# A graph-attention kernel: the adjacency mask dropped, the column sum's operand widened, the prologue reordered

## What was changed

VectorE no longer reads a mask: the same instruction takes the int32 adjacency tile as it landed and multiplies by it. ScalarE no longer makes masks; for the flag alone it squares every two tiles less one half, with an accumulated sum (`test_bits`). A buffer of the ring is free when both VectorE and ScalarE are done with it. The column sum's operand has 128 rows in place of 64. In the prologue TensorE gets dummy products (`keep_warm`), ScalarE evicts all of `h`, the running minimum is taken over three groups in place of four, and the order of several steps is another. In the first round ScalarE makes high features eight tiles ahead, the first four tiles go to other banks first, and the last two tiles, in place of four, are taken bank pair by bank pair.

```diff
-        mean_rows = sb("mean_rows", [64, D], fp16)
-        tiny = sb("tiny", [64, P], bf16)
+        mean_rows = sb("mean_rows", [P, D], fp16)
+        tiny = sb("tiny", [P, P], bf16)
...
-        RUN_GROUPS = G // 2
+        RUN_GROUPS = 3
...
-                sp.dma_start(ring[:, k, :], adjT[k]).then_inc(adj_in[k], 16)
-            with sp.Fori(1, S * T // R) as r:
-                for k in range(R):
-
-                    sp.wait_ge(mask_ready, r * R + (k - R + 1))
-                    sp.dma_start(ring[:, k, :], adjT[r * R + k]).then_inc(adj_in[k], 16)
+            for n in range(S * T):
+                if n >= R:
+
+                    sp.wait_ge(w_ready, n - R + 1)
+                    sp.wait_ge(bits_ready, (n - R) // 2 + 1)
+                sp.dma_start(ring[:, n % R, :], adjT[n]).then_inc(adj_in[n % R], 16)
             for half in range(2):

                 sp.wait_ge(last_res, 2 * half + 2)
...
+            nc.gpsimd.memset(tiny[:, :], TINY / 64)
             nc.gpsimd.memset(hs[:, :, H1:HW], 1.0).then_inc(consts_ready, 1)

...
+            def keep_warm(n):
+
+                for _ in range(n):
+                    nc.tensor.matmul(ps[:, 6, 0:P], tiny[:, :], tiny[:, :], start=True, stop=True)
+
             pe.wait_ge(w_in, 32)
             pe.wait_ge(a_in, 16)
             nc.tensor.matmul(ps[:, 7, 0:2], wT_sb[:, :], a_sb[:, :], start=True, stop=True).then_inc(wa_mm, 1)
+            pe.wait_ge(consts_ready, 1)
+            keep_warm(WARM_TURN[0])
             turn(0)
+            keep_warm(WARM_TURN[1])
...
+                if g == 1:
+                    keep_warm(WARM_TURN[2])
...

                 for quarter in range(4):
-                    for jb in range(T - LAST, T):
-                        products(s, first, jb, range(quarter * QB, (quarter + 1) * QB))
+                    for jb in range(T - (LAST0 if first else LAST), T):
+                        products(s, first, jb, range(quarter * QB, (quarter + 1) * QB), quarter == 3)
...
-            wait_h(pe, G - 1)
-            for jb in range(GB):
-                products(0, True, jb, range(0, HB))
-
+            pe.wait_ge(yT_ready, G)
+            for jb in range(GB0):
+                products(0, True, jb, EARLY_BANKS)
...
-            def sanitise(s, jb, first):
-
-                act.wait_ge(adj_in[jb % R], 16 * (s * (T // R) + (jb // R + 1)))
-                if not (first and jb < MR):
-
-                    act.wait_ge(w_ready, s * T + (jb - MR + 1))
-                if jb == T - 1:
-
-                    nc.scalar.activation(mask[:, jb % MR, 0:SH], ring[:, jb % R, 0:SH], ACT.Relu,
-                                         scale=LIFT).then_inc(mask_half, 1)
-                    nc.scalar.activation(mask[:, jb % MR, SH:SC], ring[:, jb % R, SH:SC], ACT.Relu,
-                                         scale=LIFT).then_inc(mask_ready, 1)
-                else:
-                    nc.scalar.activation(mask[:, jb % MR, :], ring[:, jb % R, :], ACT.Relu,
-                                         scale=LIFT).then_inc(mask_ready, 1)
+            def test_bits(s, pair, first):
+
+                for k in (2 * pair, 2 * pair + 1):
+                    act.wait_ge(adj_in[k % R], 16 * (s * (T // R) + (k // R + 1)))
+                if not (first and pair < 2):
+
+                    act.wait_ge(bits_ready, s * (T // 2) + (pair - 1))
+                k = 2 * pair % R
+                nc.scalar.activation(junk[:, pair % 2, :, :], ring[:, k:k + 2, :], ACT.Square, bias=-0.5,
+                                     accum_out=bits[:, bass.ds(s * (T // 2) + pair, 1)]).then_inc(bits_ready, 1)

...
             deviations(0)
-            act.wait_ge(w_in, 32)
-            nc.scalar.activation(square[:, :], wT_sb[:, :], ACT.Square, accum_out=norm2[:, :]).then_inc(norm_ready, 1)
...
-            sanitise(0, 0, True)
+            deviations(5)
             rectify(4)
-            deviations(5)
+            rectify(5)
             read_h(3)
-            rectify(5)
-            sanitise(0, 1, True)
-            read_h(4)
             rectify(6)
-            read_h(5)
+            rectify(7)

             act.wait_ge(bias_ready, 1)
...
-            def masks(s, first):
+            def rounds(s, first):
                 for jb in range(T):
-                    if not first or jb >= EARLY:
-                        sanitise(s, jb, first)
-                    if first and EARLY <= jb < T - 1:
-                        g_high(jb + 1)
+                    if jb % 2 == 1:
+                        test_bits(s, jb // 2, first)
+                    if first and jb + AHEAD < T:
+                        g_high(jb + AHEAD)
...
+            act.wait_ge(w_in, 32)
+            act.wait_ge(mean_mm, 1)
+            nc.scalar.activation(square[:, :], wT_sb[:, :], ACT.Square, accum_out=norm2[:, :]).then_inc(norm_ready, 1)
...
-                if jb < T - 1:
-
-                    dve.wait_ge(mask_ready, s * T + (jb + 1))
+                dve.wait_ge(adj_in[jb % R], 16 * (s * (T // R) + (jb // R + 1)))

...
                 else:
                     nc.vector.scalar_tensor_tensor(
                         w[:, jb % WR, :], cp[:, bass.ds(s * SC, SC)], cqp[:, jb, 1:2],
-                        mask[:, jb % MR, :], ALU.max, ALU.min).then_inc(w_ready, 1)
+                        ring[:, jb % R, :], ALU.max, ALU.mult).then_inc(w_ready, 1)
...
-            def read_h(g):
-
-                dve.wait_ge(h_mm, g + 1)
-                to, of = h_tiles(g)
-                nc.vector.tensor_copy(to, of).then_inc(h_dve, 1)
-
             weights(0, 0, True)
-            read_h(6)
+            weights(0, 1, True)
             g_low(0)
-            weights(0, 1, True)
             g_low(1)
+
+            weights(0, 2, True)
+            g_low(2)
...
             dve.wait_ge(mean_hi, 1)
-            nc.vector.scalar_tensor_tensor(mean_rows[32:64, 0:F], ps[32:64, 6, 0:F], MEAN, mean_rows[32:64, 0:F],
+            nc.vector.scalar_tensor_tensor(mean_rows[64:P, 0:F], ps[64:P, 4, 0:F], MEAN, mean_rows[64:P, 0:F],
                                            ALU.mult, ALU.subtract).then_inc(mean_ready, 1)
...
+            dve.wait_ge(bits_ready, S * T // 2)
+            nc.vector.reduce_max(ext[:, 2:3], bits[:, :], AX.X)
```

More of the change, by code:

```diff
@@ L67, in gat_kernel @@
     GB0 = 4
+    LOW_AT = 4
     LAST = 4
-    WARM = 24
-    EARLY = 4
+    LAST0 = 2
+    WARM = 30
+    WARM_TURN = (6, 14, 10)
+    AHEAD = 8
     COPY_AT, ELU_AT, ADD_AT, OUT_AT = 5, (9, 11, 13, 15), 2, 20
@@ L78, in gat_kernel @@
     SMAX = 3.75
+    BITS = 2 * SC * 0.25 + 0.5
     RUNNING = math.log(2.0)
@@ L114, in gat_kernel @@
         ext = sb("ext", [P, 3])
-        viol = sb("viol", [P, 6])
+        viol = sb("viol", [P, 7])
         flag = sb("flag", [P, 1], i32)
@@ L122, in gat_kernel @@
         ring = sb("ring", [P, R, SC], i32)
-        mask = sb("mask", [P, MR, SC], bf16)
+        junk = sb("junk", [P, 2, 2, SC], bf16)
+        bits = sb("bits", [P, S * T // 2])
         w = sb("w", [P, WR, SC])
@@ L206, in gat_kernel @@
         g_lo = sem("g_lo")
-        mask_ready = sem("mask_ready")
+        bits_ready = sem("bits_ready")
         w_ready = sem("w_ready")
-        mask_half = sem("mask_half")
         w_half = sem("w_half")
@@ L242, in gat_kernel @@
         DVE_TILES = [1, 1, 1, 1, 1, 1, 1, 3]
-        H_DVE = (6,)
-        H_ACT = tuple(g for g in range(G) if g not in H_DVE)
-        RUN_GROUPS = G // 2
+        RUN_GROUPS = 3
+        EARLY_BANKS, LATE_BANKS = (0, 1, 6, 7), ((2, 3), (4, 5))
         block = ctx.enter_context(nc.Block())
@@ L254, in h_tiles @@
         def h_tiles(g):
[L256 to L264, removed]
+            v = ps[:, 2 + 2 * (g % 2):4 + 2 * (g % 2), 0:2 * HC].rearrange("p b (k c) -> p b k c", k=2)
+            return hs[:, g * GT:(g + 1) * GT, 0:HC].rearrange("p (b k) c -> p b k c", k=2), v
         def chosen(eng):
@@ L294, in _ @@
             with sp.If(general == 1):
-                sp.wait_ge(mask_ready, S * T)
+                sp.wait_ge(w_ready, S * T)
+                sp.wait_ge(bits_ready, S * T // 2)
                 sp.dma_start(row_adj, adj_v[0]).then_inc(gen_adj, 16)
@@ L395, in _ @@
                 if g >= 2:
-                    wait_h(pe, g - 1)
+                    pe.wait_ge(h_act, g - 1)
+                if g == LOW_AT + 2:
+                    pe.wait_ge(bias_ready, 1)
                 for k in range(GT):
-                    last = nc.tensor.matmul(ps[:, 2 + 2 * (g % 2) + k // 2, (k % 2) * 256:(k % 2) * 256 + HC],
+                    last = nc.tensor.matmul(ps[:, 2 + 2 * (g % 2) + k // 2, (k % 2) * HC:(k % 2 + 1) * HC],
                                             yT[:, g % 2, k * P:(k + 1) * P], ww[:, :], start=True, stop=True)
                 last.then_inc(h_mm, 1)
+                if g == 1:
+                    keep_warm(WARM_TURN[2])
                 if g == 2:
@@ L405, in _, with products @@
                     c_wide(1)
-                if g == 5:
+                if g == LOW_AT:
```

(76 more changed lines are left out.)

17 lines of the change are left out of this document (5 added, 12 removed).

## The program it belongs to

```python
def _L0_gnn_ref(x, adj, W, a):            # x 4096x128, adj 4096x4096 int32 of 0 and 1
    h = x @ W                             # W 128x128
    s1 = h @ a[:F_out, 0]
    s2 = h @ a[F_out:, 0]
    e = leaky_relu(s1[:, None] + s2[None, :], negative_slope=0.2)
    scores = where(adj > 0, e, -9e15)
    attention = softmax(scores, axis=1)
    return elu(attention @ h)
h = maximum(layernorm(x, axis=-1), 0.0)
out = x + _L0_gnn_ref(h, adj, W, a)
```

## Where the time went without the edit

| what | value |
|---|---|
| median of 3 runs (lowest to highest) | 220.44 us (219.81 to 221.11) |
| the profiled execution: its time, its span | 221.06 us, 219.3 us |
| busy share of the span: TensorE, VectorE, ScalarE, GpSimd | 93%, 91%, 77%, 11% |
| VectorE's weight, 128x1024 (`w<-cp,cqp,mask`, L819): median of one | 1.277 us, first at 24.0 us |
| ScalarE's mask, 128x1024 and 128x512 (L561, L556): mean of one | 1.049 us, 0.614 us |
| VectorE's low features (L826), ScalarE's high features (L546): mean of one | 0.346 us, 0.392 us |
| VectorE's eviction of `h` (L833), ScalarE's (L536): mean of one | 0.7 us, 0.596 us |
| HBM traffic over the span | 333 GB/s |
| round to round (same instruction in rounds 2, 3, 4) | 77.73, 123.26, 168.75 us |

### Profiler output for the unedited kernel

The page is one execution under the profiler, slowest core; times in us unless marked ns, Lnnn a source line. Parts: engine busy times, 40 slices in busy tenths (PEclk is TensorE's granted clock), DMA queues, the critical chain, the costliest instruction groups (busy, mean ns, idle before and its releaser), DMA issues.

```text
span 219.3 us, 6188 instructions
## 1 busy us (share of the span) xinstructions
PE 204.2 (93%) x2215; PEld 178.4 (81%) x2215; DVE 199.6 (91%) x301; ACT 169.5 (77%) x275; POOL 24.4 (11%) x44
## 2 busy tenths in 40 slices
PE   6599969999999899999999999999999999999990
PEld 6488759888886789999877899998868999989680
DVE  2939899999999989999999699999996999999974
ACT  2349999999998199999881699998834999985042
POOL 1447011000000000004100000013000000050023
PEclk9859999999999999999999999999999999999997
DMA  6999999999999999999999999999999998011002
GB/s 161 372 418 422 415 419 421 422 418 417 421 416 418 415 412 391 385 345 392 383 419 418 368 332 395 343 360 401 406 412 420 291 413 321 0 51 45 0 1 100
DMA packets 20497, 73.25 MB, mean 334 GB/s; under 512 B 2420, under 2 KB 2688, under 8 KB 20352
## 3 DMA queue, kind: packets, MB, share of 16 engines
q1 hardware_dynamic: 19440, 69.74, 81.7%
q0 software_dynamic: 608, 3.16, 3.5%
q10 hardware_dynamic: 432, 0.13, 0.2%
HBM read 70.91 MB, written 2.11 MB: 333 GB/s over the span
## 4 chain that ended last, share of the span: by engine, by line
ACT 40%; PE 28%; issue 15%; DVE 11%; DMA 2%; POOL 1%; ACTq 0%; SPq 0%; DVEq 0%
ACT mask L561 25%; PE ps L430 15%; PE ps L433 9%; DVE w L819 7%; ACT gs L546 5%; ACT en L634 3%; ACT acc L636 3%; DMA xs<-in_x 2%; PE ps L398 2%; PE ps L432 2%; ACT hs L536 1%; ACT w L529 1%; PE ps L369 1%; POOL w L323 1%; DVE res L904 1%
## 5 line engine op out<-in xcount | busy, mean ns | idle before, releaser
L430 PE MATMUL ps<-gs,w 128*128 128x258 f16 x1024 | 176.5, 273 | 4.2 <-DVE gs L826 2.6
L433 PE MATMUL ps<-gs,w 128*128 128x129 f16 x1024 | 173.8, 220 | 0.0
L819 DVE SCALAR_TENSOR_TENSOR w<-cp,cqp,mask 128x1024 f32<-128x1024 bf16 (+1 forms) x124 | 158.0, 1327 | 1.0 <-ACT mask L561 0.6
L561 ACT ACTIVATE mask<-ring 128x1024 bf16<-128x1024 int32 x124 | 124.2, 1049 | 4.3 <-DVE w L819 2.4
L430 PEld LDWEIGHTS ps<-gs,w 128*128 128x128 f16 x1024 | 99.9, 98 | 21.0 <-DVE gs L826 6.2
L433 PEld LDWEIGHTS ps<-gs,w 128*128 128x128 f16 x1024 | 99.9, 98 | 2.1
L336 POOL TENSOR_TENSOR res<-en,xs 128x1024 f32<-128x1024 f32 x3 | 7.1, 2364 | 149.5 <-DVEq L879 149.5
L621 ACT COPY acc<-ps 128x516 f32<-128x516 f32 x6 | 3.5, 590 | 19.2 <-PE ps L433 19.2
L546 ACT ACTIVATE gs<-hs,vf 128x129 f16<-128x129 f32 x32 | 12.3, 392 | 0.0
L398 PE MATMUL ps<-ww,w 128*128 128x130 f32 x64 | 10.5, 317 | 1.0 <-ACT w L529 0.9
L323 POOL TENSOR_SCALAR w<-xs,rstd,shift 128x128 f32<-128x128 f32 x22 | 10.1, 472 | 10.3 <-DVE shift L716 9.1
(11 more groups left out here) (78 smaller groups left out, 76.4 us busy)
## 6 DMA issues: line engine op xcount, KB each, us to landing
ring<-in_adjT SPq DMA_DIRECT2D x128, 512.0 KB, 10.3
xs<-in_x SPq DMA_DIRECT2D x3, 512.0 KB, 6.4
cp<-c_scratch POOLq DMA_DIRECT2D x1, 1536.0 KB, 10.3
out<-res POOLq DMA_DIRECT2D x3, 512.0 KB, 7.6
xs<-in_x SPq DMA_DIRECT2D x2, 256.0 KB, 3.6
out<-res SPq DMA_DIRECT2D x2, 256.0 KB, 2.0
wT_sb<-in_wT ACTq DMA_DIRECT2D x1, 64.0 KB, 4.3
ww<-in_W ACTq DMA_DIRECT2D x1, 64.0 KB, 5.6
```

The lines of the kernel that those rows point to most:

```text
L430: nc.tensor.matmul(ps[:, i, 0:2 * D], hi, gs[:, jb, :], start=(jb == 0), stop=False)
L433: last = nc.tensor.matmul(ps[:, i, 0:D], lo, gs[:, jb, 0:D], start=False, stop=(jb == T - 1))
L561: nc.scalar.activation(mask[:, jb % MR, :], ring[:, jb % R, :], ACT.Relu, scale=LIFT).then_inc(mask_ready, 1)
L819: nc.vector.scalar_tensor_tensor(w[:, jb % WR, :], cp[:, bass.ds(s * SC, SC)], cqp[:, jb, 1:2], mask[:, jb % MR, :], ALU.max, ALU.min).the ...
```

## A guess before measuring

The prediction took TensorE to bound rounds two to four, with VectorE next and already setting the first round. It summed 220.4 - 5 (rounds two to four) - 0.7 (first round) - 2 (prologue) = 212.7 us, range 209 to 217 us.

## Timing with the edit

Change in run time: -2.6%.

The changed kernel takes 214.38 us (median of 4 runs, 213.71 to 215.92), the kernel before 220.39 us (4 runs, 219.81 to 221.11): a ratio of 0.9736, with a 95% interval of 0.9675 to 0.9797. The profiled execution took 214.69 us, its span is 213.0 us.

The account below looks back on a forecast made before the run.

Parts of the forecast that it names:

- TensorE sets rounds two to four: Rounds two to four: TensorE sets the pace; a round falls from 45.5 to 43.8 us, 5 us over three.
- VectorE's wait for the accumulators at the boundary: Round boundaries: part of VectorE's time not busy is this wait, which shrinks as TensorE lags less; no separate size.
- VectorE comes next: Rounds two to four: behind TensorE, VectorE is the next limit, busy 42.9 us of a round.
- 7 us less TensorE work: Column-sum products: 128 rows in place of 64 save 0.22 us on each of 32, 7 us of TensorE.
- The multiply by the int32 tile costs the same: VectorE's weight: multiplying by the int32 tile takes as long as with the 2-byte mask, 1.28 us.
- the forecast's way of ending slower: VectorE reads the int32 tile 10% slower, 0.13 us on 128 tiles: round 47 us, time about 226 us; slower 0.06.
- The masks' removal has no term in the rounds: Rounds: no gain credited for dropped masks; the prologue counts ScalarE losing four of 1.05 us each.
- The estimate of 1.95 us for a test: ScalarE: a test of two tiles, about 1.95 us, replaces two masks of 1.05 us, with no loss.
- The prologue, 2 us and 0.7 us for an eviction given up: Prologue: first weights some 2 us earlier; first round, VectorE's already: about 0.7 us from the eviction it gives up.
- The clock, which the forecast named first: Prologue: dummy products should lift TensorE's granted clock from 0.72, part of the some 2 us gained there.
- The forecast's 7.7 us: Whole kernel: 5 us in rounds two to four, 0.7 in the first round, 2 in the prologue.

## Review

### Why the forecast held, and which of its terms were off

The main cause of the 6.0 us is TensorE's column-sum product with 64 rows, which cost 0.27 us between pairs of 0.167 us and costs 0.06 us with 128 rows. A round is taken here from VectorE's last weight of one round to that of the next, and the tail is what follows the last of them. With the operand widened alone in the kernel before, rounds three and four took 43.83 us in place of 45.5 and the tail 11.2 in place of 12.6, together 4.7 us, and the time was 216.07 us; with the narrow operand put back in the changed kernel the rounds took 45.67 and 45.51 us, the tail 12.6, and the time was 218.66 us. All the rest of the change is thus worth about half a percent (ratio 0.9948, 0.9914 to 0.9981).

**TensorE sets rounds two to four: right for three and four, wrong for two.** The forecast gave 43.8 us for a round and 5 us for three; they measured 43.73, 44.20 and 43.82, and 4.0 us in all. In rounds three and four TensorE's lag is VectorE's wait for the accumulators at the boundary, as the forecast has it: 2.0 us each before, 0.4 us with the operand widened alone, 2.0 us again with the narrow operand put back. Round two had been 44.75 us, not 45.5, and the widened operand alone left it at 44.74, while TensorE's waits for VectorE in it grew from 1.0 to 2.3 us: the dear product was not on its path. Its gain of 1.0 us comes neither from the 128 rows alone nor from the masks' removal alone (44.74 as well); with 64 rows in the changed kernel it took 43.92. The gain is VectorE's wait at the boundary behind round one, 0.92 us before and none in the changed kernel, with either operand. That wait ends with ScalarE's second copy of the banks, which starts 2.67 us behind the first in the kernel before, 1.26 us in the changed kernel with 64 rows and about 0.5 us with 128. The changed kernel finishes the first round on two tiles in place of four; between the two halves of the banks this leaves TensorE 8 pairs of 0.167 us, 1.34 us, in place of 16, 2.67 us. So this step is the likely cause, but it was not tried alone.

**VectorE comes next: right.** The forecast had it busy 42.9 us of a round, and in round three it is busy 43.18 of 44.20 us. With the changed kernel's VectorE relieved of most of GpSimd's add, round two took 41.83 us but rounds three and four still 44.19 and 43.38, and 1.5 us reached the end: neither engine alone holds the changed kernel. Of the 7 us less TensorE work, of which the forecast let 5 through, 4.7 reached the end with the operand widened alone.

**The multiply by the int32 tile costs the same: right.** 1.277 us before and after, so the forecast's way of ending slower, a weight 10% longer, did not come.

**The masks' removal has no term in the rounds: right.** Done alone it left rounds two to four at 135.74 us to the hundredth. It made the kernel 0.4% slower; by the timelines one test of 1.9 us then stood ahead of an eviction in the prologue. The estimate of 1.95 us for a test is near: 1.895 us and an accumulator read of 0.186 us, overlapping in part.

**The prologue, 2 us and 0.7 us for an eviction given up: mis-sized, 1.1 us.** The first weight did start 2.6 us earlier. The step that failed is that this reaches the end of round one: in the new order VectorE waits 0.43 + 0.43 us for ScalarE's first features and 1.17 us for the column sum, which TensorE issued behind a fourth tile that VectorE had to make first. With that matmul two tiles sooner and the fifth eviction of `h` ahead of the last rectify, these waits fell to 0.43 us, and round one ended 2.0 us earlier. The clock, which the forecast named first, did the smaller part: without the dummy products the granted clock of 10 to 20 us fell back to 0.74 and the first weight came only 0.77 us later. And 1.1 us up to the end of round one is no more than executions of one prologue differ by: the kernel before with the operand widened alone has the old prologue and ended round one at 69.74 us (a granted clock of 0.86 from 10 to 20 us in place of 0.72), against 70.96 without that edit; a second profile of the changed kernel ended it at 71.14 us, against 69.89. How much of the 1.1 us is the change's stays open.

**The tail: left out of the sum.** It fell by 1.2 us, as TensorE ends nearer behind VectorE's last weight; with 64 rows it was 12.6 us in both orders, with 128 rows 11.2 to 11.4. The forecast's 7.7 us were 1.0 too many in the rounds and 1.6 too many up to the end of round one, and 1.2 too few here; the profiles fell by 6.3 us, the medians by 6.0. That it came so near is in part luck: in round two the widened operand brought nothing, and what made up for it were the tail and a step of the change to which the forecast gave no gain.

**What took the difference between executions.** The new order leaves TensorE idle for 2.0 us near 23 us. In one of two profiled executions of the changed kernel the clock then falls from 2.4 to 1.2 GHz (0.57 granted on the mean of 24 to 28 us), the next 16 matmuls take 3.68 us in place of 2.02, and the time is near 215.9 in place of 214.4 us. With the eviction early, the gap was 1.37 us and all six runs lay between 213.39 and 214.19 us; that the shorter gap did this is not shown, as a kernel that kept the gap (the changed one with most of GpSimd's add left out) had five of six runs within 0.4 us on the same chip. With the column sum's matmul early as well there were upper runs again (214.9 beside 213.1 us; with the add on VectorE too, 213.1 to 213.7 beside 211.6 us), and with that matmul early alone they lay at 216.5 us and above. In each of these the upper runs have the lower mean granted clock (0.979 to 0.991 against 0.993 to 0.999 in the lower ones), but where in the kernel it fell is open.

### What to carry to other kernels

Where a stage is at the limit of TensorE, look for the few instructions of another shape in the row: 32 small products of 64 rows cost 8.6 us of TensorE here (0.27 us each) and 1.9 us when they had 128 rows like their neighbours, and 4.7 us of the difference reached the end. A chain of waits can name an engine that works ahead in a ring of buffers without its being the limit: here 40% of the chain was ScalarE's, and without the masks the rounds did not change. Take the work away alone before you believe it. After a reorder, check what the earlier start waits for next: a gain at the first instruction counts only as far as the engine that sets the pace stays busy.

### What the hardware showed that was not expected

A weight load for 64 rows among loads for 128 rows was not hidden behind the running product: it waited 0.16 us for issue each time, 16 times in two rounds, and with 128 rows no such wait is left, though the load itself takes 0.09 and 0.10 us.

GpSimd's add holds VectorE up. In the changed kernel's timelines of the two engines, one weight of two beside the add is 2.2 us longer than the usual 1.28:

```profile
99.44 4.69 DVE L809 SCALAR_TENSOR_TENSOR w<-cp,cqp,ring 128x1024 f32<-128x1024 int32 x2 [0.24 <-DVE en L861]
```

```profile
99.48 2.37 POOL L329 TENSOR_TENSOR res<-en,xs 128x1024 f32<-128x1024 f32 x1 [65.23 <-DVEq L864]
```

With an eighth of the add the longest weight was 1.58 us, and with the add on VectorE (1.22 us) it was 1.29: VectorE spends less on GpSimd's work than it loses beside it, and in the kernel with the eviction and the column sum's matmul early round two took 42.78 us in place of 44.18. That the time gains by it is not clear of the noise (212.43 and 213.14 us, with overlapping intervals). The Trainium skill, page "SBUF — State Buffer", section "Who interferes with whom", says that a VectorE instruction with two SBUF inputs contends with a GpSimd instruction that reads SBUF; the trace agrees. The section also says that the order of issue decides which of the two is blocked; by the starts shown the weight came 0.04 us before the add, and yet the weight was the one that lost 2.2 us, so the trace does not bear that part out.

The same idle gap of TensorE, 2.00 us, was followed by a granted clock of 1.00 in one execution and of 0.57 in another. The Trainium skill, page "TensorE: Matmul & The Clock Gate", section "What's actually happening", calls the number of slow matmuls at a kernel's start "run-variable". The page speaks of the start alone; here it was the 16 matmuls behind a gap in the prologue that were slow in one profile and not in the other.
